# First tile of x loaded through two queues, an exponential moved behind two evacuations, eleven fillers and one

### Which function is being tuned?

```python
x = x + L0_attn(_layernorm(x))             # the part whose start is changed
x = x + L0_xattn(_layernorm(x), ctx_1024, ctx_1024)
x = x + L0_ffn(_layernorm(x))

def _mamba(x, in_proj_w, conv_w, conv_b, dt_bias, A_log, D, ...):
    zxbcdt = x @ in_proj_w.T               # needs the normalised x, transposed
    xBC = silu(causal_conv(xBC, conv_w) + conv_b)
    dt = softplus(dt_raw + dt_bias)
    dA = exp(dt * -exp(A_log))             # exp(A_log): the decay rates, neg_a
    ...
```

### Which lines change?

The first tile of x is loaded in two halves of 64 partitions (XD is 64), one by each queue, and both halves count on the same semaphore, so its statistics wait for 32. The exponential of the decay rates stands behind the two evacuations, and a dummy exponential on a preset tile stands where it was. Whoever reads `small` next on ScalarE waits for it itself. The fillers ahead of the first transpose are eleven in place of nine, and the one behind the second transpose stands between the two. On GpSimd `identity` becomes `masks(0)`, with the same order of work.

```diff
@@ -250,7 +250,7 @@
     m.sp_part, m.xp_part = m.coef[:, :, len(ATANH2)], m.coef[:, 0:C * XH, len(ATANH2)]
     m.den_abs = sb("den_abs", [P, C * XH])
     m.tiny = sb("tiny", [P, C])
-    m.unused = sb("unused", [P, 3])
+    m.unused = sb("unused", [P, 4])
 
 
 SEMS = (
@@ -393,7 +393,7 @@
 
     @block.sync
     def _(sp):
-        sp.dma_start(m.x[:, 0, :], a["x"][:, 0, :]).then_inc(s["x_in0"], 16)
+        sp.dma_start(m.x[0:XD, 0, :], a["x"][0:XD, 0, :]).then_inc(s["x_in0"], 16)
         sp.dma_start(m.w_first, a["w_first"]).then_inc(s["w_first_in"], 16)
         sp.dma_start(m.w_rest, a["w_rest"]).then_inc(s["w_rest_in"], 16)
         sp.dma_start(unit(0), a["ffn_w"][0]).then_inc(s["ffn_w_in0"], 16)
@@ -423,17 +423,17 @@
             return pool.affine_select(out=t[:], in_=t[:], pattern=pattern, compare_op=compare, fill=fill, base=0,
                                       channel_multiplier=mult)
 
-        def identity():
-            pool.memset(m.ident[:], 0.0)
-            pool.memset(m.minus_half[:], -0.5).then_inc(s["filled"], 1)
-            pool.wait_ge(s["filled"], 1)
-            select(m.ident, [[-1, P]], ALU.not_equal, 1.0, 1).then_inc(s["consts"], 1)
-
         def clear_keys():
             pool.memset(m.kT[:], 0.0).then_inc(s["no_keys"], 1)
 
         def masks(k):
             if k == 0:
+                pool.memset(m.ident[:], 0.0)
+                pool.memset(m.minus_half[:], -0.5).then_inc(s["filled"], 1)
+                pool.wait_ge(s["filled"], 1)
+                select(m.ident, [[-1, P]], ALU.not_equal, 1.0, 1).then_inc(s["consts"], 1)
+                return
+            if k == 1:
                 pool.wait_ge(s["preset"], 1)
                 select(m.le, [[1, P]], ALU.is_ge, 0.0, -1).then_inc(s["consts"], 1)
                 return
@@ -564,12 +564,12 @@
             root(m.rh[:, c * XH:(c + 1) * XH], m.den[:, c * XH:(c + 1) * XH], "rh_ready", c + 1, "den_ready")
 
 
-        identity()
+        masks(0)
         clear_keys()
         layer_rstd(0, 0)
         layer_rstd(0, 1)
-        masks(0)
         masks(1)
+        masks(2)
         kv_gate()
         steps(0)
         steps(1)
@@ -975,13 +975,13 @@
 
         def begin():
             pe.wait_ge(s["ones_set"], 1)
-            keep_warm(bank[7], 9)
+            keep_warm(bank[7], 11)
 
 
         begin()
         turn_u(0)
+        keep_warm(bank[7], 1)
         turn_u(1)
-        keep_warm(bank[7], 1)
         channels(0, 0)
         time_step(0)
         time_step(1)
@@ -1080,11 +1080,14 @@
 
         def last_tap(k):
             act.wait_ge(s["xbc_ps"], k + 1)
+            if k == 0:
+                act.wait_ge(s["small_in"], 16)
             act.activation(m.conv[:, k, :], xbc[k], ACT.Copy, scale=m.conv_w[:, ORDER[k], CONV - 1:CONV])\
                 .then_inc(s["tap_ready"], 1)
 
         def tap_matrices():
             act.wait_ge(s["consts"], 1)
+            act.wait_ge(s["small_in"], 16)
             for i, k in enumerate(PE_TILES):
                 for tap in range(CONV):
                     last = act.activation(m.taps[:, i * CONV + tap, :], m.ident[:], ACT.Copy,
@@ -1225,7 +1228,7 @@
                 act.wait_ge(s["h_ready"], 2 * PIECES[p][0] + PIECES[p][1] + 1)
             act.activation(g, v, ACT.Square, scale=BEND).then_inc(s["act_bent"], 1)
 
-        unused = iter([m.unused[:, k:k + 1] for k in range(3)])
+        unused = iter([m.unused[:, k:k + 1] for k in range(4)])
 
         def load_table(function):
 
@@ -1237,10 +1240,13 @@
             act.activation(m.zs[:, c, 0:DI], turn_ps[c], ACT.Silu).then_inc(s["z_ready"], 1)
 
         def begin():
+            act.dma_start(m.x[XD:, 0, :], a["x"][XD:, 0, :]).then_inc(s["x_in0"], 16)
             act.dma_start(m.x[:, 1, :], a["x"][:, 1, :]).then_inc(s["x_in1"], 16)
             act.dma_start(m.small[:], a["small"]).then_inc(s["small_in"], 16)
+            load_table(ACT.Exp)
+
+        def exp_decay_rates():
             act.wait_ge(s["small_in"], 16)
-            act.wait_ge(s["preset"], 1)
             act.activation(m.neg_a[:], m.head_c[:, 1, :], ACT.Exp).then_inc(s["exp_a"], 1)
 
         def exp_steps():
@@ -1256,6 +1262,7 @@
         begin()
         turned(m.uT, 0, "u_ps", "uT_ready")
         turned(m.uT, 1, "u_ps", "uT_ready")
+        exp_decay_rates()
         tap_matrices()
         exp_steps()
         pad(0)
@@ -1622,7 +1629,7 @@
             chain.up(dve.tensor_reduce(xf_amax[c], blocks(mid), AX.X, ALU.max, apply_absolute_value=True))
 
         def first_stats(c):
-            dve.wait_ge(s[f"x_in{c}"], 16)
+            dve.wait_ge(s[f"x_in{c}"], 16 * (C - c))
             row_stats(0, c)
 
         presets()
```

### What does the profiler show before the change?

The page is one execution under the profiler, slowest core; times in us unless marked ns, Lnnn a source line. Parts: engine busy times, 40 slices in busy tenths (PEclk is TensorE's granted clock), DMA queues, the critical chain, the costliest instruction groups (busy, mean ns, idle before and its releaser), DMA issues.

```text
span 100.9 us, 1741 instructions; the slowest of 8 cores (98.1 to 100.9 us)
## 1 busy us (share of the span) xinstructions
PE 93.8 (93%) x578; PEld 78.3 (78%) x578; DVE 69.9 (69%) x203; ACT 50.1 (50%) x115; POOL 52.4 (52%) x79
## 2 busy tenths in 40 slices
PE   5969999999999889999999999999999996999890
PEld 5939887355899779998999988999898663667550
DVE  6633788947877849597288956645975889978711
ACT  0525249954943646407315624644637746435351
POOL 6290597114996489069979943005326314644400
PEclk9997699999999999999999999999999999999999
DMA  1999999999960000000000000000000000000011
GB/s 37 169 280 308 312 309 346 333 317 280 300 263 28 0 0 6 3 0 3 0 0 6 0 0 0 0 0 0 0 6 0 3 0 0 0 0 0 0 55 55
DMA packets 3305, 8.63 MB, mean 86 GB/s; under 512 B 480, under 2 KB 1632, under 8 KB 3040
## 3 DMA queue, kind: packets, MB, share of 16 engines
q1 hardware_dynamic: 3008, 8.33, 27.0%
q10 hardware_dynamic: 288, 0.19, 0.9%
HBM read 8.25 MB, written 0.26 MB: 84 GB/s over the span
## 4 chain that ended last, share of the span: by engine, by line
PE 77%; DVE 7%; DMA 6%; ACT 4%; issue 2%; POOL 1%; POOLq 1%; ACTq 0%
PE ps L779 14%; PE ps L946 8%; PE ps L789 7%; PE ps L633 7%; PE ps L664 6%; DMA small<-in_small 6%; PE ps L753 4%; PE ps L699 4%; PE ps L736 3%; PE ps L681 3%; PE ps L963 3%; PE ps L866 3%; PE ps L886 3%; PE ps L902 3%; PE ps L729 2%; PE ps L673 2%
## 5 line engine op out<-in xcount | busy, mean ns | idle before, releaser
L779 PE MATMUL ps<-xnT,w_fc 128*128 128x128 f32 x128 | 14.9, 276 | 0.4 <-ACT xnT L1142 0.4
L779 PEld LDWEIGHTS ps<-xnT,w_fc 128*128 128x128 f32 x128 | 14.6, 192 | 0.5 <-ACT xnT L1142 0.5
L946 PE MATMUL ps<-w_gu,xnT 128*128 128x384 f32 (+1 forms) x32 | 10.0, 465 | 0.6 <-ACT xnT L1075 0.6
L946 PEld LDWEIGHTS ps<-w_gu,xnT 128*128 128x128 f32 x32 | 5.9, 190 | 4.1 <-ACT xnT L1075 1.1
L505 POOL TENSOR_TENSOR wv<-ffn_w,w_inv 128x704 f32<-128x704 f32 x6 | 8.3, 1389 | 1.0 <-DVE w_inv L1554 0.7
L520 POOL TENSOR_TENSOR ffn_w<-wv,w_scale 128x704 f32<-128x704 f32 x6 | 8.2, 1388 | 0.2 <-DVE wv L1560 0.2
L789 PE MATMUL ps<-w_fc,hid 128*128 128x256 f32 x32 | 7.5, 382 | 0.0
L538 POOL TENSOR_TENSOR rstd<-mv,minus_half 128x1 f32<-128x1 f32 x6 | 3.3, 550 | 7.5 <-DVE mv L1362 7.4
L664 PE MATMUL ps<-uT,w_in 128*128 128x256 f32 (+1 forms) x24 | 6.7, 438 | 0.5 <-ACT uT L1075 0.5
L963 PE MATMUL ps<-w_in,steps 128*128 128x256 f32 (+1 forms) x24 | 6.2, 396 | 0.3 <-ACT steps L1202 0.3
L789 PEld LDWEIGHTS ps<-w_fc,hid 128*128 128x128 f32 x32 | 5.8, 190 | 0.7
(11 more groups left out here) (221 smaller groups left out, 230.3 us busy)
## 6 DMA issues: line engine op xcount, KB each, us to landing
ffn_w<-in_ffn_w SPq DMA_DIRECT2D x6, 352.0 KB, 10.9
w_fc<-in_w_fc SPq DMA_DIRECT2D x1, 2048.0 KB, 19.4
w_fc<-in_w_fc SPq DMA_DIRECT2D x1, 1024.0 KB, 20.9
w_in<-in_w_z SPq DMA_DIRECT2D x1, 512.0 KB, 8.8
w_out<-in_w_out SPq DMA_DIRECT2D x1, 512.0 KB, 12.3
w_in<-in_w_rest SPq DMA_DIRECT2D x1, 384.0 KB, 6.0
w_in<-in_w_first SPq DMA_DIRECT2D x1, 264.0 KB, 5.3
kF<-in_ctxT SPq DMA_DIRECT2D x1, 256.0 KB, 19.8
```

The lines of the kernel that those rows point to most:

```text
L779: last = pe.matmul(to[:, tile(j)], m.w_fc1[:, kk, col:col + P], m.xnT[:, kk, tile(c)], start=(kk == 0), stop=(kk == KD - 1))
L946: last = pe.matmul(to[:, 0:w], m.xT[:, c, k, :], m.w_gu[:, k, at:at + w], start=(k == 0), stop=(k == KD - 1))
```

### How long did it take before?

| | before |
| --- | --- |
| time, median of 3 | 104.0 us |
| the profiled execution's own time | 102.65 us |
| its span, slowest core (core 6) | 100.9 us |
| spans of the 8 cores | 98.1 to 100.9 us |
| TensorE busy on core 6 | 93.8 us, 93% |
| TensorE busy on core 6 from 5.0 to 7.4 us | 1.41 of 2.40 us |
| granted TensorE clock, 7.4 to 14.0 us, core 6 / core 0 | 0.74 / 1.00 |
| load of `x`, issue to landing, core 6 | 2.9 and 3.1 us |
| load of `w_first`, issue to landing, core 6 | 5.3 us, issued at 1.23 us |
| load of `small`, issue to landing, core 6 | 5.6 us, issued at 1.22 us |

### What was expected?

The prediction took TensorE, busy 93% of the span, as the bound: 0.3 us of earlier start and about 1.5 us of clock, together 1.8 us on the core that sets the end, giving 102.3 us, range 100.9 to 104.2.

### What happened to the run time?

The edit cost 3.7% of the run time.

The changed kernel takes 107.30 us, the median of 4 runs (107.13 to 107.56), where the kernel before takes 104.31 us, the median of 4 (102.92 to 118.08), on the same chip. The ratio is 1.037 with a 95% interval of 1.027 to 1.047: it is slower, by 3.7%. Ratios use undisturbed executions alone: those in which cores of one die were slowed together and those over 1.5% above the fastest of the same kernel are left out, which leaves for the kernel before 102.92 and 104.00 us here and 102.25 and 102.49 us beside the first four experiments, so that a ratio can be higher than that of the two medians.

What follows compares the result with a forecast made beforehand.

Steps and rivals of the forecast that it cites:

- TensorE is the bound, and what counts is when its first product starts and at which clock.: Whole kernel: TensorE busy 93% of the span; on the slowest core the first product starts at 7.38 us.
- Taking `small` and the exponential off the path, with the fillers, gains 0.3 us of start and 1.5 us of clock.: Before the first product: up to 0.7 us earlier, about 0.4 us given back; fillers mostly keep about 1.5 us of clock.
- The two terms: Slowest core: 0.3 us of earlier start and about 1.5 us of clock, together 1.8 us.
- Two more fillers end at 6.1 to 6.25 us and give back 0.4 us.: Ahead of the first transposes: two more at 0.47 us each, where nine end at 5.32 us; about 0.4 us lost.
- The split brings 0.2 us at best, the second tile being issued 0.4 us later.: First tile's load: half a tile still has most of its 2.9 us; second tile and small issued 0.4 us later.
- The clock is mostly kept.: TensorE before the first product: fillers reaching up to the transposes, one between them, mostly keep about 1.5 us of clock.
- The way to the other side: Before the transposes: eleven half-clock fillers hold back ready transposes by 0.9 us on every core, one core's clock falls: 104.8 us.

Runs made afterwards that it cites:

- the first four experiments: Changed kernel with split undone, 100.99 us; kernel before with split alone, 108.04 us; changed kernel with 24 fillers, 104.17 us; changed kernel with weights held back, 106.84 us.

### Why was the prediction wrong?

The cause of the slowdown is the split load. The half tile took the place of the second tile at the head of ScalarE's queue. The second tile was issued at 1.41 us instead of 0.79 us, together with the first weights, and took 4.0 to 6.2 us to land instead of 2.6 to 3.5 us. In their orders of work VectorE and TensorE both come to it before the first product, so that product started at 7.69 to 10.29 us instead of 6.26 to 7.38 us, and TensorE, idle until then, fell to half clock on seven of eight cores. With the load whole again and all else of the change kept, the kernel took 100.99 us, against 107.30 us for the change; with the split alone it took 108.04 us, against 104.48 us for the kernel before.

- *TensorE is the bound, and what counts is when its first product starts and at which clock.* Right. With 24 fillers in place of 11 bridging the idle time, a core that started at 10.36 us ended at 102.3 us; one of the changed kernel that started at 10.29 us, after 3.74 us of idle time, ended at 105.8 us.
- *Taking `small` and the exponential off the path, with the fillers, gains 0.3 us of start and 1.5 us of clock.* Borne out where it could be seen alone, in the profiles: with the load whole again the slowest core spanned 99.2 us against 100.9 us before, its first product 0.3 us earlier (7.07 against 7.38 us), and 92.1 instead of 93.5 us behind it, with no core at half clock. The ratio of the times was 0.988 with an interval of 0.975 to 1.001, which just includes no change, though four of the five executions were faster than all eight of the kernel before. How much of it is the exponential's and how much the fillers' no run tells apart. The two terms make 1.8 us, and 104.0 less 1.8 is 102.2 us, not the 102.3 us forecast; the 0.2 us of the split stand outside the sum.
- *Two more fillers end at 6.1 to 6.25 us and give back 0.4 us.* They ended between 5.25 and 6.17 us. In the changed kernel they delayed nothing, since x was later still. With the load whole again they did on the slowest core: its first normalised tile was written by 5.26 us, and the transposes started at the end of the fillers, at 5.96 us.
- *The split brings 0.2 us at best, the second tile being issued 0.4 us later.* This is the step that failed. It took the delay of the issue for the delay of the landing. The issue came 0.62 us later, as the half tile takes 0.57 us to issue where the whole one took 0.41 us, and the flight, counted from the start of the issue, grew by about 2 us (5.15 us in the median of the cores, against 3.1 us before). With the weights held back until the second tile had landed, the flight was 3.4 us in the median of one execution, so most of the growth, 1.75 us, is the company of the weights on the same engines. In the medians the split alone cost 3.6 us, in place of a gain of 0.2 us. The gain was not there either: the statistics of the first tile started at 3.21 to 4.17 us, as before. The Trainium skill, page "DMA: Bandwidth & Descriptors", section "Rules for kernel authors", advises against splitting a transfer into two partition halves, since both halves go over all 16 engines in either case; the unchanged start of the statistics agrees. Its section "Queues, rings and completion order" says that each engine takes turns between the queues packet by packet, which fits a tile that lands late when weights are queued at the same moment; no run here shows single packets.
- *Not in the sum: the orders of the engines.* By the prediction's silence a late second tile was taken to concern the second tile alone. VectorE took its statistics before it normalised the first, and TensorE transposed it before its first product. With VectorE's order alone changed, so that it normalises the first tile before it waits for the second, the first transposes moved to 5.41 to 6.08 us and the first product still started at 8.18 us or later.
- *The clock is mostly kept.* It was not: the idle time behind the fillers, which they were to close, grew to 3.74 us on the slowest core by the late second tile, and seven cores fell.
- *The way to the other side was named as the fillers holding back ready transposes, 104.8 us.* The wrong one: the transposes were not ready, and the late second tile was not among the dangers named.

### What carries over to other kernels?

Here a load's place in the first microsecond was worth more than its size: the tile that was issued behind another load and beside the weights was issued 0.62 us later and landed some 2.7 us later, its flight having grown by 2 us. Before moving a load back, follow every engine's order to see which work stands behind it, not only the work that reads it. Where the first products wait on loads, price the idle time twice, once as a later start and once as half clock behind it: here 3.2 us (first product at 10.29 against 7.07 us with the load whole) and 3.6 us. Fillers can bridge such a wait, but too many hold up what is ready: 24 of them kept the clock and still delayed transposes by some 1.7 us on the slowest core, an estimate from a tile written by 7.66 us and transposes that started at 9.50 us.

### What did the runs show of the hardware?

Eleven fillers ahead of the first transposes did not protect against the longer wait. In the changed kernel core 1, idle for 0.95 us between fillers and transposes, kept 2.4 GHz, while core 4, idle for 3.74 us, was at 1.2 GHz through most of 7.4 to 14 us (granted clock 0.51). The fall can come well after the idle time: on core 0, idle from 5.8 to 8.0 us, the record shows 1.00 until 8 us, 0.81 from 8 to 9 us and 0.50 from there to 14 us, while TensorE was busy again. Nor does the length of the idle time alone decide: with VectorE's order changed, core 3 and core 4 both sat idle for 1.8 us between the filler behind the first transposes and the second transposes, and core 3 kept full clock (products of 384 ns) while core 4 fell (535 ns). The Trainium skill, page "TensorE: Matmul & The Clock Gate", section "What's actually happening", says that the throttled state is the default and that activity releases it; the profiled execution with 24 fillers, which reached the transposes on every core and kept full clock on every core, agrees.

The record of the clock can miss a fall altogether: in the changed kernel core 2 shows 1.00 in every stretch from 5 to 17 us, while its products of 256 columns took 552 ns in the mean in place of 384 ns.

A load of 64 partitions takes longer to issue than one of 128: 0.55 and 0.57 us on the two queues, against 0.38 and 0.41 us for the whole tile.

The kernel before scatters by itself: in its eight runs beside the first experiments one to four cores spanned 100.5 us or more, the others 98.1 to 99.4 us, and the time went from 102.25 to 105.83 us. With the load whole and the rest of the change kept, four of the five runs went from 100.72 to 102.08 us. That this is the clock is seen in the one profile of before, whose core 6 fell; in the eight runs 9 of the 16 long core spans go with a mean clock of 0.983 or less, and the other 7 with a record of 1.000, so for these it is not shown.
